# Generator weights in 8 chunks of 32 steps in 4 slots, in place of 16 chunks of 16 steps in 7 slots

## What was changed

A chunk holds 32 steps (2 MB, 16 KB a partition) where it held 16 (1 MB, 8 KB). There are 8 of them, and 4 slots (8 MB) where there were 7 (7 MB). The portions are the same 18 with the same sizes, in the same order on every engine; two of them now read from one chunk and wait for the same semaphore. The last chunk is loaded in pieces of 16, 8, 4 and 4 steps. A chunk is loaded over an old one when both portions of the old one are made. Ahead of `shared_rows`, `up_bias` and `down_w` the queue had chunks 0 and 1, and has chunk 0 of twice the size.

```diff
-STEPS = 16
+STEPS = 32
+PART = 16
 CHUNKS = 2 * BN // STEPS
 DOWN_CHUNKS = CHUNKS // 2
-SLOTS = 7
+SLOTS = 4
...
-LAST_PIECES = ((0, 8), (8, 4), (12, 4))
-PORTIONS = [(c, 0, STEPS) for c in range(CHUNKS - 1)] + [(CHUNKS - 1, first, steps) for first, steps in LAST_PIECES]
+LAST_PIECES = ((0, 16), (16, 8), (24, 4), (28, 4))
+PORTIONS = [(c, first, PART) for c in range(CHUNKS - 1) for first in range(0, STEPS, PART)] + [
+    (CHUNKS - 1, first, steps) for first, steps in LAST_PIECES]
+DOWN_PORTIONS = BN // PART
...
                 if c >= SLOTS:
-                    sp.wait_ge(portion_made, c - SLOTS + 1)
+                    sp.wait_ge(portion_made, (c - SLOTS + 1) * STEPS // PART)
...
             load_chunk(0)
-            load_chunk(1)
             sp.dma_start(shared_sb[:], shared_rows).then_inc(shared_in, 16)
             sp.dma_start(up_bias_row[:], up_bias).then_inc(up_bias_in, 16)
             sp.dma_start(down_raw[:], down_w).then_inc(down_in, 16)
-            for c in range(2, CHUNKS):
+            for c in range(1, CHUNKS):
                 load_chunk(c)
```

More of the change, by code:

```diff
@@ L58 @@
 KEEP_WARM = (8, 2)
-LAST_PIECES = ((0, 8), (8, 4), (12, 4))
-PORTIONS = [(c, 0, STEPS) for c in range(CHUNKS - 1)] + [(CHUNKS - 1, first, steps) for first, steps in LAST_PIECES]
-assert C * K == P and P * K == D and COLS <= TILE and STEPS * TILE <= HALF
+LAST_PIECES = ((0, 16), (16, 8), (24, 4), (28, 4))
+PORTIONS = [(c, first, PART) for c in range(CHUNKS - 1) for first in range(0, STEPS, PART)] + [
+    (CHUNKS - 1, first, steps) for first, steps in LAST_PIECES]
+DOWN_PORTIONS = BN // PART
+assert C * K == P and P * K == D and COLS <= TILE and PART * TILE <= HALF
 def portions_until(matrix, end):
@@ L253, in _ @@
                 pool.tensor_tensor(result, one, other, op).then_inc(rms_steps, 1)
-            for q in range(DOWN_CHUNKS):
+            for q in range(DOWN_PORTIONS):
                 place_portion(pool, q)
@@ L453, in turn_portion @@
                 if q >= COPIES:
-                    matrix, n = divmod(q - COPIES, DOWN_CHUNKS)
+                    matrix, n = divmod(q - COPIES, DOWN_PORTIONS)
                     dve.wait_ge(w1_made[matrix], n + 1)
@@ L511, in _ @@
             residual(3)
-            for q in range(DOWN_CHUNKS, 13):
+            for q in range(DOWN_PORTIONS, 13):
                 turn_portion(q)
```

## The program it belongs to

```python
# layer 0: conditioned RMS norm, gated MLP with quantised down projection, residual
scale = cond @ norm_w.T + 1.0
h = x * (scale[:, None, :] * rsqrt(mean(x * x) + EPS))
val, gate = split(h @ up_w.T, 2)
h = val * gelu(gate)
x = act_quant(h) @ weight_quant(down_w).T + x
# layer 1: adapter whose two matrices are generated for each sequence from cond
dWd = ((cond @ Wdd.T + bdd) * 0.1).reshape(B, 128, 256)   # Wdd is (128*256, 64), 8 MB
dWu = ((cond @ Wdu.T + bdu) * 0.1).reshape(B, 256, 128)   # Wdu is (256*128, 64), 8 MB
down = relu(einsum('bld,bnd->bln', x, Wd + dWd) + bd)
out = x + einsum('bln,bdn->bld', down, Wu + dWu) + bu
```

## Where the time went without the edit

| what | value |
|---|---|
| time, median of 3 runs | 77.36 us (76.12, 77.36, 78.26) |
| profiled execution | span 76.1 us, the slowest core (core 0); cores 73.1 to 76.1 us |
| granted TensorE clock, median of die 0 and of die 1 | 0.960 and 0.987 |
| TensorE busy, core 0 | 68.2 us (90%) |
| chain that ended last | PE 75%, DMA 9%, DVE 5%, ACT 3% |
| SyncE's waits for TensorE before loading a chunk | 8 and 1 waits, 40.5 and 1.9 us |
| idle time on core 0 before the generator's products, by releaser | 5.5 us "issue", 0.4 us VectorE |
| the same on core 7 | 3.5 us "issue", 2.2 us chunk DMA |
| share of the 16 DMA engines, 12 to 60 us on core 0 | 0.98 to 1.02, at 333 to 352 GB/s |
| granted clock on core 0, 20 to 30 and 30 to 40 us | 0.89 and 0.83 |
| portions 10, 11, 12 on core 0 | 3.06 us from 60.25 us on; weights of portion 12 loaded at 62.22 us |

### One profiled run, no edit

The page is one execution under the profiler, slowest core; times in us unless marked ns, Lnnn a source line. Parts: engine busy times, 40 slices in busy tenths (PEclk is TensorE's granted clock), DMA queues, the critical chain, the costliest instruction groups (busy, mean ns, idle before and its releaser), DMA issues.

```text
span 76.1 us, 1259 instructions; the slowest of 8 cores (73.1 to 76.1 us)
## 1 busy us (share of the span) xinstructions
PE 68.2 (90%) x452; PEld 45.2 (59%) x452; DVE 46.9 (62%) x91; ACT 29.6 (39%) x51; POOL 17.0 (22%) x32
## 2 busy tenths in 40 slices
PE   4898399999999999999999999979999994999750
PEld 4696397786588287384683837454449811494440
DVE  0100399947969492382999767886586069863860
ACT  6104599827075057949674300955130210000000
POOL 5100601860002304004044220044439300000000
PEclk9999999999999888888889999999999999999999
DMA  0979999998899999999999999999999999960004
GB/s 6 135 226 291 304 312 384 358 319 284 285 345 375 293 375 371 358 332 340 310 319 366 345 358 362 327 327 323 353 336 366 293 353 284 323 234 3 0 0 138
DMA packets 4183, 21.70 MB, mean 285 GB/s; under 512 B 465, under 2 KB 850, under 8 KB 2130
## 3 DMA queue, kind: packets, MB, share of 16 engines
q1 hardware_dynamic: 4178, 21.63, 86.5%
HBM read 21.11 MB, written 0.52 MB: 284 GB/s over the span
## 4 chain that ended last, share of the span: by engine, by line
PE 75%; DMA 9%; DVE 5%; ACT 3%; issue 3%; SPq 1%; DVEq 0%; ACTq 0%
PE bank_g L594 17%; PE bank L544 12%; PE bank L545 11%; PE bank L546 11%; DMA x_in<-in_x_rows 9%; PE bank L607 5%; PE bank L626 5%; PE bank_t L560 3%; DVE columns L457 3%; PE bank L620 2%; PE bank L571 2%; DVE w L189 2%; PE bank_y L579 2%; ACT hid L306 1%; PE bank_g L552 1%
## 5 line engine op out<-in xcount | busy, mean ns | idle before, releaser
L594 PE MATMUL bank_g<-chunk,cond_blocks 128*32 128x512 f32 (+2 forms) x144 | 17.6, 573 | 0.5 <-DVE columns L457 0.4
L457 DVE STREAM_TRANSPOSE columns<-bank_g 128x512 f32<-128x512 f32 (+2 forms) x18 | 11.7, 652 | 6.5 <-PE bank_g L594 6.5
L189 POOL TENSOR_TENSOR w<-columns,base 128x256 f32<-128x256 f32 x8 | 8.1, 1018 | 30.0 <-DVE columns L457 22.4
L544 PE MATMUL bank<-up_hi,h_lo 128*128 128x512 f32 x32 | 14.4, 450 | 0.0
L545 PE MATMUL bank<-up_lo,h_hi 128*128 128x512 f32 x32 | 13.7, 429 | 0.0
L546 PE MATMUL bank<-up_hi,h_hi 128*128 128x512 f32 x32 | 13.5, 422 | 0.0
L397 DVE TENSOR_TENSOR hid<-gelu,bank 128x512 f32<-128x512 f32 x8 | 5.5, 686 | 7.3 <-ACT gelu L284 5.8
L626 PE MATMUL bank<-ones 128*128 128x128 f32 x44 | 8.8, 366 | 1.0 <-POOL ones L228 1.0
L626 PEld LDWEIGHTS bank<-ones 128*128 128x128 f32 x44 | 7.8, 266 | 2.7 <-issue 1.7
L284 ACT ACTIVATE gelu<-bank,rms 128x512 f32<-128x512 f32 x8 | 5.5, 690 | 9.9 <-PE bank L546 8.2
L544 PEld LDWEIGHTS bank<-up_hi,h_lo 128*128 128x128 f32 x32 | 6.8, 213 | 2.9 <-DVE h_lo L390 0.8
(11 more groups left out here) (64 smaller groups left out, 65.4 us busy)
## 6 DMA issues: line engine op xcount, KB each, us to landing
chunk<-in_gen_w SPq DMA_DIRECT2D x15, 1024.0 KB, 18.0
up_raw<-in_up_w SPq DMA_DIRECT2D x4, 512.0 KB, 8.7
down_raw<-in_down_w SPq DMA_DIRECT2D x1, 1024.0 KB, 18.3
shared_sb<-in_shared_rows SPq DMA_DIRECT2D x1, 512.5 KB, 16.5
x_in<-in_x_rows SPq DMA_DIRECT2D x1, 512.0 KB, 7.1
chunk<-in_gen_w SPq DMA_DIRECT2D x1, 512.0 KB, 11.7
chunk<-in_gen_w SPq DMA_DIRECT2D x2, 256.0 KB, 11.9
out<-out_sb SPq DMA_DIRECT2D x1, 256.0 KB, 2.9
```

Of the source, the lines that this page charges most:

```text
L189: engine.tensor_tensor(w1[:, matrix, :, :, cols], made.rearrange("p n (k b) -> p b k n", k=K), shared, ALU.add).then_inc(w1_made[matrix], 1)
L457: dve.transpose(columns[:, q % COPIES, cols], bank_g[q % 2][:, cols]).then_inc(portion_turned, 1)
L544: pe.matmul(bank[:], lo, up_hi[:, piece, k, :], start=(k == 0), stop=False)
L594: last = pe.matmul(bank_g[q % 2][own, 0:steps * TILE], cond_blocks[:], chunk[:, slot, first:first + steps, own], start=True, stop=True, ti ...
```

## Expected

The prediction took TensorE to bound the slowest core (75% of the chain of waits). A 0.8 us stall at portion 0, less up to 0.5 for longer rows, gave 77.4 + 0.5 = 77.9 us, between 76.2 and 79.9.

## Timing with the edit

Change in run time: +5.2%.

The kernel with 8 chunks of 2 MB takes 5.3% more time: the ratio to the kernel before is 1.0525, with a 95% interval of 1.040 to 1.065. The profiled execution took 80.84 us, and its slowest core has a span of 79.1 us. A ratio compares only executions in which neither die ran longer than the other at a lower clock (two of the four here, 80.75 and 80.84 us, the others took 86.50 and 86.79 us), and where the half clock behind a pause left too few of these, the text gives the median of all executions.

The account below looks back on a forecast made before the run.

Parts of the forecast that it names:

- the pause at portion 0: TensorE at portion 0 waits for the second megabyte too: 0.8 us on core 0, 2.6 us on core 7.
- the clock behind it: After portion 0, a stall of 2 us may also cost clock; no size, only a longer upper side of the range.
- The queue stays full: DMA queue beside TensorE, busy without a gap from 12 to 60 us: stays full, its end stays where it is.
- the slot waits leave no gap in it: Slot waits in the DMA queue ask for no portion later than before; 2 MB still freed after portions 1, 3, 5, 7.
- the 0.5 us subtracted for them: In the weight loads, half as many requests with rows twice as long might move a little faster: up to 0.5 us less.
- rival for a faster kernel: Weight loads 3 to 5% faster, and the portion 0 pause spares the lowered clock: about 75.6 us; chance 0.10 (over 2% faster).
- Later waits are covered by the first: At portions after 0, stalls largely overlap with the first; on core 0 no wait is left at portion 12.
- early cores end at 75 to 76 us: Cores ahead of core 0 are held at portion 12 and reach the end at 75 to 76 us.

## Looking back

### Why the prediction was wrong

The main cause of the 5.3%: a portion (16 steps of the generator, made by TensorE in one go) waits for the whole 2 MB chunk that holds it, so TensorE stands still where the second megabyte is still under way, and after such a pause half of its clock is gone for a while on some core. With the same slots and layout but a semaphore for each megabyte the ratio is 1.0027. With the kernel before and that one wait added at portion 0 the median is 81.52 us (quickest 79.88) beside 77.49.

The prediction said 77.9 us (76.2 to 79.9), about 0.5 us more than before. Two terms of its sum failed: the pause at portion 0, put at 0.8 us, was 2.6 us on the core that became the slowest, and the clock behind it, put at nothing, cost 2.7 us more there. Point by point:

**The queue stays full, and the slot waits leave no gap in it: right, but the landings moved.** The DMA share is 1.00 to 1.02 from 20 to 60 us on core 0 after the change, and the mean rate of the eight cores is 336 GB/s, against 339 before. But the 14th megabyte, which portion 12 needs, landed at 63.3 us on core 0 where the prediction kept it at 62.4, and 1.3 us later in the mean of the cores. Rows twice as long moved nothing faster, so the 0.5 us subtracted for them was not there, nor the gain of 3 to 5% that the prediction's rival for a faster kernel gave them. The Trainium skill, DMA: Bandwidth & Descriptors, section Rules for kernel authors, asks for 128 partitions and at least 1 MiB for each DMA; the trace agrees as far as it goes, since both sizes meet that rule and move within 1% of the same rate.

**The pause at portion 0 on the slowest core, put at 0.8 us: mis-sized.** The right mechanism was named, and even its size on an early core, 2.6 us. The term was taken from core 0, which in the profile before was the last to come to portion 0, at 18.70 us, as its first products on `x_in` had started late (8.91 us, on core 1 at 8.05). Which core comes late changes: in the profile with every chunk in halves it is core 2. The second megabyte landed at 19.1 to 20.3 us on all cores before, and at 19.2 to 20.9 after. After the change the pause was 1.8 to 3.5 us on all eight cores, and 3.2 us on core 0 itself. Core 5, which became the slowest, had come to portion 0 at 18.00 us before.

**The clock: the step that failed.** The prediction said that a pause of 2 us "may also cost clock" and gave it no term in the sum. On the slowest core it is as large as the pause: portion 1 followed portion 0 by 9.53 us where it had been 6.82, so 2.7 us are lost to a granted clock of 0.50, the level of 1.2 GHz. The other three cores that fell lost 1.6 us in the same place (8.2 us from portion 0 to portion 1, against 6.7 on the cores that did not fall). With eight cores and the time of the slowest, it is enough that one falls: four of eight did. It was not the only way to be late: a core that kept its clock ended at 79.0 us beside 79.1, as its output took up to 3.3 us to land. Filler products in the pause kept the clock whole and moved the ratio from 1.0525 to 1.032, so about 2 of the 5 per cent are the clock; the two intervals meet at 1.040, so this share is rough. The Trainium skill, TensorE: Matmul & The Clock Gate, section What's actually happening, says that "the default state is throttled, and activity releases the throttle"; the trace agrees in part, 0.50 behind a wait for a chunk on 18 of the 32 cores in four profiles, 1.00 on the other 14 in spite of their waits, and 1.00 on all eight where filler stood in the pause. The rival for a faster kernel also said that the pause would spare the lowered clock (0.81 on all cores in the profile before, at its lowest). It was gone, which gave core 5 back 0.56 us between portions 1 and 2, but no run credits that to the pause: the kernel with every chunk in halves has no such pause, and its profile shows 1.00 on all cores from 20 to 60 us. The Trainium skill, TensorE: Matmul & The Clock Gate, section Seeing it yourself, tells of a limit at 13/16 of the clock when three cores of a die run dense products; 0.81 on all cores of both dies in the profile before agrees with it, the 1.00 in that other profile, with the same products on eight cores, does not.

**Later waits are covered by the first, and early cores end at 75 to 76 us: wrong.** They are covered only on a core that was already delayed enough. The four cores that kept their clock waited again at portion 2 (up to 1.66 us) and at portion 12 (up to 1.77 us), and ended at 75.4 to 79.0 us. The prediction had portion 12 on an early core held to 62.4 us; with the pause at portion 0 filled, portion 12 was held until 62.2 to 64.0 us on all eight cores, and the kernel was 3.2% slower at full clock. With the first pause removed by splitting chunk 0, the pause moved to portion 2 (up to 4.57 us) and the median was 7.3% above that of before; with chunks 0 and 1 split it moved to portion 12 (up to 4.77 us), and the kernel was 7.7% slower. So the pauses are not to be added up. A core is held wherever it arrives before the chunk, and the earlier it comes the longer it stands, which also makes a fall of the clock more costly, up to four of the eight cores with half clock under the last products of the kernel.

**What stays open.** Which pause makes the clock fall is not settled: cores paused 3.03 and 3.48 us and kept it, others paused 2.09 and 2.20 us and lost it. The whole requests of 2 MB also landed later than the same bytes in two requests (chunk 6 at 63.2 to 64.1 us in the mean of the cores against 62.3 to 62.9 us), and splitting them removed the longer wait and this delay together. Requests of 1 MB under one semaphore for each chunk would tell the two apart; this was not tried. The wait added to the kernel before shows only what the first gate costs without it.

### What to carry to other kernels

The size of a load that a consumer waits for is a latency, whatever the queue's rate: with a full queue, doubling the load delays the use of its first half by the time of the second (here 3.3 us, the mean of the cores from the first megabyte's landing to the second's before), at each place where the consumer comes early. Keep a semaphore for each piece that is consumed, even where slots and layout are larger. Take the arrival of every core, not of the one that was slowest, when you size a new wait; and where TensorE will stand still for a few us, add the half clock behind it (1.4 to 2.9 us here) or fill the pause.

### What the runs showed of the hardware

- Half clock after a short pause: waits of 2.09 to 4.77 us in a stream of products were followed by 0.50 on about half of the cores, with 1.4 to 2.9 us lost each time; 3.3 us of products of ones in the same place left the clock at 1.00 on all cores.
- Removing a pause can make a kernel slower, by moving the pause to a place with more behind it: 1.0525 (1.040 to 1.065, from two executions) with all pauses, 1.0774 (1.065 to 1.089) with the two early ones gone, 1.0027 with every chunk in halves.
- Requests of 1 MB and of 2 MB, with rows of 8 KB and of 16 KB, moved at nearly the same rate, 339 and 336 GB/s for a core from 20 to 60 us with all eight cores reading. But the end of a 2 MB request landed 0.3 to 1.8 us later than that of the same bytes in two requests (chunk 6, mean of the cores, one profile for each kernel).
